# Routed loops ended at 23 and 39 tiles, gates carried in the rows, and new work lists in a four-layer transformer kernel

**Profile.** How to read it: one execution, slowest core, us unless ns; L and a number is a source line. 1 busy time by engine, 2 the same in 40 slices (tenths; PEclk the granted TensorE clock), 3 DMA queues, 4 the chain that set the end, 5 groups by cost and what they waited for, 6 DMA issues and landing times.

```text
span 853.6 us, 12648 instructions
## 1 busy us (share of the span) xinstructions
PE 671.0 (79%) x3729; PEld 441.4 (52%) x3729; DVE 590.9 (69%) x1857; ACT 302.7 (35%) x697; POOL 216.2 (25%) x225
## 2 busy tenths in 40 slices
PE   3788969789878999767689866779998982499990
PEld 2454535452342343235489634657765552499980
DVE  3576686967687777877545578388877686477673
ACT  4122313145324455433276254044152341144332
POOL 4210100301212032113334531023112237234431
PEclk9999999999989999985599755699999995699995
DMA  8999999400000000000121300000004001112216
GB/s 279 251 159 158 175 159 161 62 1 1 0 1 1 25 1 13 1 0 10 41 56 56 99 0 0 1 1 1 1 2 198 24 23 47 41 49 55 65 52 173
DMA packets 70360, 52.20 MB, mean 61 GB/s; under 512 B 5248, under 2 KB 67644, under 8 KB 70057
## 3 DMA queue, kind: packets, MB, share of 16 engines
q1 hardware_dynamic: 66729, 44.26, 27.8%
q0 software_dynamic: 3584, 7.37, 2.6%
HBM read 22.07 MB, written 29.55 MB: 60 GB/s over the span
## 4 chain that ended last, share of the span: by engine, by line
PE 44%; DVE 36%; issue 6%; ACT 3%; DMA 3%; DVEq 3%; POOL 2%; SPq 2%; POOLq 0%
PE pa L1889 5%; DVE x L692 5%; PE pa L532 5%; PE py L547 4%; PE td L582 4%; PE pa L1036 4%; DVE nmax L1366 4%; PE pa L515 3%; DVE g L730 3%; DVE shifted L732 3%; PE py L1898 3%; PE td L490 3%; DVE bn_st L628 2%; PE py L1047 2%; DVEq L1783 2%
## 5 line engine op out<-in xcount | busy, mean ns | idle before, releaser
L892 POOL TENSOR_TENSOR rstd_x<-var,mhalf 128x4 f32<-128x4 f32 x32 | 33.4, 1043 | 252.2 <-DVE var L635 252.2
L1753 POOL DMA_INDIRECT outputs<-qT,dest x64 | 63.8, 997 | 110.2 <-DVE dest L1836 95.5
L1889 PE MATMUL pa<-xnT,shifted 128*128 128x128 f32 x672 | 86.7, 285 | 1.5 <-DVE shifted L1793 0.8
L1889 PEld LDWEIGHTS pa<-xnT,shifted 128*128 128x128 f32 x672 | 82.9, 201 | 2.3 <-DVE shifted L1793 1.2
L1036 PE MATMUL pa<-qT,K 128*128 128x512 f32 (+1 forms) x160 | 76.8, 616 | 6.0 <-DVE x L692 5.2
L849 ACT ACTIVATE xn_rows<-x,shift_x,rstd_x 128x128 f32<-128x128 f32 x128 | 52.5, 484 | 70.3 <-POOL shift_x L894 70.3
L1161 ACT ACTIVATE prob<-pa,nmax 128x512 f32<-128x512 f32 (+1 forms) x80 | 54.5, 685 | 54.9 <-DVE nmax L1366 53.5
L866 ACT ACTIVATE prob<-pa 128x512 f32<-128x512 f32 (+1 forms) x96 | 49.2, 605 | 46.7 <-PE pa L532 46.7
L1366 DVE TENSOR_REDUCE nmax<-pa 128x1 f32<-128x512 f32 (+1 forms) x80 | 52.7, 685 | 17.3 <-PE pa L1036 16.7
L1793 DVE COPY shifted<-big 128x688 f32 (+1 forms) x72 | 36.8, 511 | 33.6 <-ACT prob L1861 13.6
L1898 PE MATMUL py<-shifted,prob 128*128 128x128 f32 x432 | 58.4, 279 | 1.5 <-DVE prob L1828 1.5
(11 more groups left out here) (232 smaller groups left out, 1249.2 us busy)
## 6 DMA issues: line engine op xcount, KB each, us to landing
...
outputs<-qT,dest POOLq DMA_INDIRECT x64, 2.4
```

The costliest lines, as they stand in the source:

```text
L1753: pool.indirect_dma_start(w.outputs[:, :], bass.IndirectOffsetOnAxis(ap=w.dest[:, j:j + 1], axis=0), w.tile_y[:, j, :], None).then_inc(s.y ...
L1889: mm = pe.matmul(w.pa[:, bank, i * P:(i + 1) * P], first[:, j, (half * nc + i) * P:(half * nc + i + 1) * P], w.tile_rowsT[:, j * P:(j + 1) ...
```

**Starting point.**

| what | value |
|---|---|
| time, median of 3 (lowest to highest) | 856.87 us (853.4 to 859.47) |
| profiled execution, its time and its span | 855.47 us, 853.6 us |
| busy PE, DVE, ACT, POOL | 671.0, 590.9, 302.7, 216.2 us |
| chain that ended last, by engine | PE 44%, DVE 36%, issue 6%, ACT 3%, DMA 3%, DVEq 3%, POOL 2% |
| mean granted clock of the profiled execution | 0.887 |
| PEclk, 40 slices of 21.3 us | 9999999999989999985599755699999995699995 |

**Reference program.**

```python
# x: 4 images x 512 tokens x 128, float32; ctx: 4 x 77 x 128; D = 128, 16 heads of 8
x = x + tanh(g_xattn[0]) * L0_xattn(layernorm(x), ctx, ctx, mask, ...)  # softmax attention over 77 keys
x = x + tanh(g_ffn[0])   * L0_ffn(layernorm(x), ...)    # 8 experts of 128x128, top 2
x = x + tanh(g_xattn[1]) * L1_xattn(layernorm(x), ...)  # two key sets, softmax over the queries (axis=1)
x = x + tanh(g_ffn[1])   * L1_ffn(layernorm(x), ...)    # top 1 of 8: y = w2.gelu(w1 x + b1) + b2, F = 512
x = x + tanh(g_xattn[2]) * L2_xattn(layernorm(x), ...)  # top 32 keys
x = x + tanh(g_ffn[2])   * L2_ffn(layernorm(x), ...)    # expert chosen by position
x = x + tanh(g_xattn[3]) * L3_xattn(ctx, ctx, layernorm(x), ...)
# last layer: top 2 of 8, F = 344
w, idx = top_k(x @ Ws + bs, 2); w = softmax(w)
y = (silu(x @ Wg[e]) * (x @ Wu[e])) @ Wd[e]
x = x + tanh(g_ffn[3]) * sum over the two of w * y
```

**Patch.**

- Both loops run one turn less, and a last turn of three tiles is written out behind them, without loads, transposes and weight copies for a next turn.
- A row in DRAM has 130 columns instead of 129: the gate stands in the last one. The loop multiplies y by the gate as it copies it out of PSUM, and the outputs are then added without a scale. A phase's scatters with two choices wait for the gates of their image.
- y leaves in two halves of two tiles, each with its own PSUM bank, its own copy and its own scatters; the last turn's second half is one tile.
- Behind the last loop SP loads the first choices' outputs and ACT the second choices'.
- In the attention over two key sets the reciprocals and the products with the values are made for four groups at once instead of two.
- ORDER_A and ORDER_C are new. ORDER_C has words C, each of which runs its digit plus one matmuls that nothing reads.

```diff
@@ -66,7 +66,9 @@
 AHEAD = 2
 ROWS_E = NB * T
 TILES_E = ROWS_E // P
-RW = P + 1
+RW = P + 2
+ROW_NO, ROW_GATE = P, P + 1
+HALF = UNROLL // 2
 TILES_ALL = (NE - 1) * TILES_E + TILES_3 + AHEAD * UNROLL
 OUT_ROWS = 2 * NB * T + UNROLL * P
@@ -96,20 +98,20 @@
 ORDER_A = words(
-    "P00 P01 P10 P02 P03 P11 P12 P13 N0 Q00 Q10 I00 I10 Q01 Q02 Q03 S00 S10 S20 Q11 S30 S01 A00 A10 A20 A30 Q12 Q13 "
-    "S11 J00 S21 S31 S02 J10 G00 S12 G10 A01 G20 A11 A21 E00 A31 E10 E20 E30 J01 B00 S22 S32 J11 G01 G11 A02 A12 G21 "
-    "B10 A22 E01 E11 E21 E31 B01 U00 A32 S03 J02 J12 S13 B11 G02 S23 G12 S33 U10 A03 G22 B20 A13 A23 A33 V00 U20 V10 "
-    "J03 B21 J13 E02 E12 V01 X00 X10 X20 E22 U01 X30 U11 E32 B02 X40 G03 X50 Y00 Y10 U21 Y20 G13 G23 Z00 Z10 V11 B12 "
-    "X01 Z20 E03 E13 U02 X11 X21 E23 Z30 U12 B22 L00 X31 X41 X51 L10 E33 V02 L20 Y01 L30 Y11 V12 U22 B03 B13 U03 X02 "
-    "B23 U13 X12 X22 R00 V03 U23 X32 V13 X42 X52 Y21 Y02 X03 Y12 R10 X13 Z01 Y22 Z11 X23 Z21 X33 X43 X53 R20 Z31 Z02 "
-    "Y03 L01 Y13 Z12 Y23 Z03 Z22 Z13 L11 Z23 Z32 L02 L21 L12 L31 Z33 L22 L32 L03 R01 L13 L23 R11 R02 L33 R21 R12 R03 "
-    "R22 R13 R23 ")
+    "P00 P01 P02 P10 P03 P11 P12 Q00 N0 I00 Q10 S00 S10 S20 I10 S30 P13 Q01 Q11 Q02 Q03 A00 A10 A20 S01 A30 Q12 S11 "
+    "J00 Q13 J10 S21 S31 G00 S02 G10 S12 G20 A01 A11 A21 E00 E10 A31 E20 J01 E30 J11 S22 G01 S32 G11 B00 A02 G21 B10 "
+    "A12 A22 A32 E01 E11 E21 E31 J02 S03 U00 B01 S13 J12 G02 B11 B20 S23 B21 S33 G12 U10 A03 G22 A13 A23 V00 A33 U01 "
+    "U20 E02 V10 J03 X00 V01 X10 J13 X20 U11 E12 X30 X40 X50 E22 Y00 Y10 E32 G03 G13 Y20 G23 B02 U21 V11 U02 B12 Z00 "
+    "B22 E03 Z10 X01 V02 Z20 E13 Z30 X11 U12 E23 L00 X21 X31 X41 L10 X51 E33 L20 B03 U22 Y01 B13 V12 L30 U03 X02 U13 "
+    "B23 X12 R00 V03 U23 V13 X22 Y11 X32 X42 X52 Y02 Y21 X03 Z01 Y12 X13 Y22 X23 Z11 X33 Z02 Z21 X43 X53 Z12 Z31 Y03 "
+    "Y13 R10 L01 Y23 Z03 Z22 Z13 L11 Z32 R20 Z23 L02 L21 L31 L12 Z33 L22 L03 R01 L32 L13 L23 R11 R02 L33 R21 R03 R12 "
+    "R13 R22 R23 ")
 ORDER_C = words(
-    "K0 K1 K2 K3 D00 D01 D10 F0 D02 Q00 D11 Q10 D12 H00 H10 Q01 Q11 Q02 M00 D03 H01 D13 M10 Q12 O00 H02 H11 O10 F1 "
-    "H12 G0 M01 E00 M02 E10 E20 E30 M11 B00 M12 O01 O02 B10 W0 O11 S00 G1 O12 S10 E01 Q03 Q13 G2 E11 S20 E21 S30 H03 "
-    "E31 A00 H13 A10 B01 A20 B11 E02 W1 M03 E12 S01 A30 E22 S11 M13 J00 O03 S21 E32 B02 J10 L00 S31 L10 O13 G3 A01 "
-    "E03 B12 A11 A21 E13 A31 E23 J01 W2 S02 E33 B03 B13 S12 S22 W3 J11 S32 S03 S13 L01 S23 A02 R0 A12 A22 T0 S33 A32 "
-    "L11 A03 A13 J02 A23 R1 J12 A33 L02 T1 L12 J03 J13 R2 L03 T2 L13 R3 T3 ")
+    "K0 K1 K2 K3 D00 D01 D10 D02 F0 Q00 D11 Q10 D12 H00 H10 Q01 Q02 Q11 M00 D03 C10 H01 M10 D13 C10 O00 Q12 H11 H02 "
+    "O10 H12 F1 G0 M01 E00 M02 E10 C10 E20 E30 B00 M11 M12 O01 B10 O02 W0 S00 O11 G1 S10 O12 Q03 E01 Q13 E11 C50 S20 "
+    "G2 E21 S30 H03 E31 A00 B01 H13 A10 A20 B11 M03 C00 W1 E02 E12 S01 A30 E22 J00 M13 S11 O03 S21 J10 E32 B02 L00 "
+    "O13 S31 G3 L10 A01 E03 A11 E13 A21 A31 B12 E23 W2 J01 S02 E33 B03 S12 B13 C20 S22 W3 S32 S03 S13 S23 J11 L01 "
+    "A02 A12 C00 R0 A22 T0 S33 A32 L11 A03 A13 J02 A23 R1 J12 T1 A33 L02 L12 J03 C40 C40 R2 T2 J13 L03 L13 R3 T3 ")
 FILLS_A = {"P0": 1, "P1": 1, "Q0": 1, "Q1": 1, "I1": 1, "G0": 1, "B0": 1, "U0": 1, "V0": 1, "V1": 1, "Y0": 1, "Z0": 1, "L0": 1, "L1": 1,
            "R1": 1}
...
@@ -593,6 +594,14 @@
             mm = pe.matmul(w.pa[0:n, 0, i * P:(i + 1) * P], w.sel1[:, c:c + n], values, start=True, stop=True)
         mm.then_inc(s.sel_full, 1)
         self.read_by(s.vals_ready, k + 1, 0)
+
+    def keep_busy(self, n):
+
+        pe, w = self.pe, self.w
+        if self.td.n:
+            pe.wait_ge(self.s.td_out, self.td.n)
+        for _ in range(n):
+            pe.matmul(w.td[:, :], w.identb[:, :], bcast(w.identb[:, :], 1, NT), start=True, stop=True)
     def ranks(self, hot):
@@ -807,18 +816,20 @@
         dve.sem_inc(s.table_ready, 1)
-    def take_outputs(self, k, loaded, choices):
+    def take_outputs(self, k):
         dve, w, c = self.dve, self.w, self.c
-        dve.wait_ge(loaded[k], 16 * choices)
-        for t in range(NT):
-            c.mark(dve.scalar_tensor_tensor(
-                w.x[:, k, t, :], w.prob[:, choices * k, t * P:(t + 1) * P], w.pick[:, 0, k, t:t + 1],
-                w.x[:, k, t, :], ALU.mult, ALU.add))
-        c.join()
-        if choices == 2:
-            dve.wait_ge(w.second_scaled, k + 1)
-            dve.tensor_tensor(w.x[:, k], w.x[:, k], tile4(w.prob[:, choices * k + 1, :]), ALU.add).then_inc(w.result, 1)
+        dve.wait_ge(w.outputs_loaded[k], 16)
+        c.link(dve.tensor_tensor(w.x[:, k], w.x[:, k], tile4(w.prob[:, k, :]), ALU.add))
+
+
+def add_outputs(dve, w):
+
+    for k in range(NB):
+        dve.wait_ge(w.outputs_loaded[k], 16 * 3)
+        dve.tensor_tensor(w.x[:, k], w.x[:, k], tile4(w.prob[:, 2 * k, :]), ALU.add).then_inc(w.first_added, 1)
+        dve.wait_ge(w.first_added, k + 1)
+        dve.tensor_tensor(w.x[:, k], w.x[:, k], tile4(w.prob[:, 2 * k + 1, :]), ALU.add).then_inc(w.result, 1)
 class Act:
@@ -900,8 +911,8 @@
             pool.wait_ge(cleared, 16)
         for j in range(s.choices):
             pool.wait_ge(s.pos_ready, k * s.choices + j + 1)
-            if j == 1:
-                pool.wait_ge(s.rows2_ready, k + 1)
+            if s.choices == 2:
+                pool.wait_ge(s.gates_in_rows, k + 1)
             src = w.xn_rows[:, k] if j == 0 else w.rows2[:, k % 2]
             for t in range(NT):
                 pool.indirect_dma_start(rows[:, :], bass.IndirectOffsetOnAxis(ap=w.pos[:, j, k, t:t + 1], axis=0),
...
@@ -1365,22 +1376,22 @@
             dve.wait_ge(s.att_full, u + 1)
             dve.tensor_reduce(w.nmax[0:n, u % 8:u % 8 + 1], w.pa[0:n, g, :], AX.X, ALU.max, negate=True).then_inc(s.max_ready, 1)
-        def values(i, g):
-
-            n, u = CUT2[i][1], (k * nc2 + i) * NG + g
-            es = w.esum[0:n, u % 8:u % 8 + 2]
-            dve.wait_ge(s.att_exped, u + 2)
+        def values(i):
+
+            n, u = CUT2[i][1], (k * nc2 + i) * NG
+            es = w.esum[0:n, u % 8:u % 8 + NG]
+            dve.wait_ge(s.att_exped, u + NG)
             c.link(dve.reciprocal(es, es))
-            dve.tensor_tensor(w.vs[0:n, u % 8:u % 8 + 2, :], w.V1[0:n, k % 2, g:g + 2, i, :], bcast(es, 2, GW),
-                              ALU.mult).then_inc(s.vs_ready, 2)
+            dve.tensor_tensor(w.vs[0:n, u % 8:u % 8 + NG, :], w.V1[0:n, k % 2, :, i, :], bcast(es, 2, GW),
+                              ALU.mult).then_inc(s.vs_ready, NG)
         if piece == 0:
             dve.wait_ge(s.vals1_ready, k + 1)
         for g in range(NG):
             if piece < nc2:
                 largest(piece, g)
-            if piece >= 1 and g % 2:
-                values(piece - 1, g - 1)
+            if piece >= 1 and g == 0:
+                values(piece - 1)
         if piece == nc2:
             dve.wait_ge(s.pv1_full, k + 1)
             dve.tensor_tensor(w.xnT[:, k], w.py[:, 0, :], w.qT[:, k], ALU.add).then_inc(s.o1_ready, 1)
...
@@ -1564,7 +1575,7 @@
         if k >= 2:
             act.wait_ge(s.rows2_scattered[k % 2], 16 * NT)
         act.activation(w.rows2[:, k % 2, :, 0:P], w.xn[:, k], ACT.Copy)
-        act.activation(w.rows2[:, k % 2, :, P:RW], w.xn_rows[:, k, :, P:RW], ACT.Copy, bias=float(NB * T)).then_inc(s.rows2_ready, 1)
+        act.activation(w.rows2[:, k % 2, :, ROW_NO:ROW_NO + 1], w.xn_rows[:, k, :, ROW_NO:ROW_NO + 1], ACT.Copy, bias=float(NB * T)).then_inc(s.rows2_ready, 1)
     def gates3(k):
         act.wait_ge(s.route_shifted, k + 1)
...
@@ -1687,12 +1698,13 @@
     def gates3(k):
-        e2, p1, p2 = w.g1[:, 4], w.pick[:, 0, k], w.pick[:, 1, k]
+        e2, p1, p2 = w.g1[:, 4], w.xn_rows[:, k, :, ROW_GATE], w.rows2[:, k % 2, :, ROW_GATE]
         dve.wait_ge(s.route_exped, k + 1)
         c.link(dve.tensor_scalar(p1, e2, 1.0, None, ALU.add))
         c.link(dve.reciprocal(p1, p1))
         c.link(dve.tensor_scalar(p1, p1, gate_col(w, 7), None, ALU.mult))
-        c.link(dve.tensor_tensor(p2, e2, p1, ALU.mult))
+        dve.wait_ge(s.rows2_ready, k + 1)
+        dve.tensor_tensor(p2, e2, p1, ALU.mult).then_inc(s.gates_in_rows, 1)
     def rows3(k):
         dve.tensor_tensor(w.both[:, :, :], w.hot[:, 0, k], w.hot[:, 1, k], ALU.add).then_inc(s.route_ready, 1)
@@ -1712,6 +1724,11 @@
 TURN_1 = [("H", 0), ("H", 1), ("H", 2), ("Y", 0), ("H", 3), ("T", 0), ("Y", 1), ("Y", 2), ("Y", 3)]
 TURN_3 = [("H", 0), ("H", 1), ("Y", 0), ("H", 2), ("Y", 1), ("H", 3), ("T", 0), ("Y", 2), ("Y", 3)]
+
+
+def last_turn(turn):
+
+    return [(name, j) for name, j in turn if name != "T" and j < UNROLL - 1]
 def loop_sync(sp, w, s, rows, turns, table_ready, scattered):
@@ -1735,35 +1752,42 @@
     sp.wait_ge(s.rows_turned, 1)
     sp.wait_ge(s.dest_taken, 1)
     load_turn(UNROLL)
-    with sp.Fori(0, turns) as it:
+    with sp.Fori(0, turns - AHEAD) as it:
         sp.wait_ge(s.rows_turned, it + 2)
         sp.wait_ge(s.dest_taken, it + 2)
```

(242 more changed lines are left out.)

11 lines of the change are left out of this document (6 added, 5 removed).

**After the run.** Faster: a run takes 2.8% less time than it did.

The changed kernel takes 832.32 us (median of 4, 831.02 to 834.56) against 857.54 us before: ratio 0.9724, 95% interval 0.97 to 0.9748, so 2.8% faster. The profiled execution has a span of 831.5 us.

What follows compares the result with a forecast made beforehand. The prediction took a long dependent chain over PE and DVE as the bound; gains of 6, 5, 1 and 6 us less 6 us lost made 12 us, so 845 us, 8 times in 10 between 827 and 860.

Steps and rivals of the forecast that it cites:

- the loops with the gates: Both routed loops and the scatters between them: 6 us and 5 us gained, 6 us lost to scatters waiting for gates.
- the scaling: Attention, four groups scaled at once: fewer reciprocals and products on DVE, but PE waits for four groups; 1 us gained.
- the lists: New order lists: fillers may lift the low clock behind the first loop, reordered steps may close waits; 6 us gained, open.
- the second loop: Third-stage loop and its end: 9 us saved at the end against 3 us lost in the turns, net 6 us gained.
- the gates in front of the second loop: Before the third-stage loop: the last image's eight scatters wait for gates listed behind the tile table; 6 us lost.
- Its turns: Third-stage loop: the first half's gate multiply and a cast delay a product PE awaits; 0.3 us a turn, 3 us in nine.
- The saving at the end: End of the third-stage loop: shorter last turn 2.2 us, earlier scatters 3.8, two load queues and plain adds some 3; 9 us.
- The first loop's stretch: End of the first-stage loop: earlier output loads give 4 us, simpler adds 1 us.
- The rival that was named: Fillers ahead of useful work and a worse first list cost 20 us, ending near 868 us; slower by over 1%: 0.19.

**Why the sum came out short and which steps failed.**

The forecast was 845 us with 827 to 860 as its range; measured were 832.32 us. The direction and the range held, the latter in part by luck: the loops with the gates missed by 9 us to one side, the scaling by 10 and the lists by 8 to the other. The sum did not hold in its parts: it took 6 us from the second loop, 5 us from the first, lost 6 us to the gates in front of the second loop, and gave 1 us to the group-wise scaling and 6 us to the lists.

**The main cause of the outcome is the first phase, 18.3 of 22.1 us between the two traces, and in it the place of the scaled values in VectorE's queue**, in the attention over two key sets. Put alone into the kernel before, the four-group scaling gave 844.24 us against 855.40, and the same place with the two-group operations kept, as many operations as before, gave 843.75 us against 856.42 (ratio 0.9844). The merged operations left behind the fourth maximum gave 859.95 us against 856.42 (ratio 1.0045). The scores of an image are handled in five pieces, and each piece in four groups of heads. Before, VectorE made the values of a piece's third and fourth group only behind all four maxima of the next piece, so TensorE's products, and in its queue the next scores, came late; from the first maximum to the last scaled value it was 3.3 us in one piece and is 1.5 us in the same piece with the new place. TensorE gains twice by it. It waits less, and it runs the products of all four groups together, each into its own 32 of the 128 output partitions, in 1.06 us, where two groups alone take 1.05 us: over the stage the products' busy time and their waits were 37.6 + 9.2 us before, 27.6 + 4.0 us with the new place alone and 20.9 + 23.3 us with the merging alone. The stage from its first scores to its last products is 172.2, 159.2 and 172.3 us long. The new list of the first phase is the second cause: alone it gave 847.74 us against 855.40 (ratio 0.9903). In the times up to the first routed tile, 6.7 and 10.5 us for the list and for the scaling add up to 17.2 of the 18.3 us. These are single traces, and three kernels with the same first phase reach that tile at 399.6, 400.8 and 402.4 us, so each is good to some 3 us.

**The step that failed: the scaling priced by operation counts.** It was priced at 1 us, as twenty reciprocals and twenty products saved against a longer wait for four groups. The diff also moved the call from `g % 2` to `g == 0`, and the forecast did not read that line as a move in a queue. The merging that it did price is worth nothing alone (859.95 us against 856.42). The Trainium skill's page "TensorE: Matmul & The Clock Gate", section "Architectural detail: the array is 16× 32×32, not 1× 128×128", calls ScalarE's and VectorE's queues strict FIFO. This case agrees: with the number of operations unchanged, the place in the queue alone moved the time by 12.7 us.

**Right in kind, mis-sized in reach: the gates in the rows.** The forecast saw that the last image's eight scatters must wait for gates behind the tile table, and took 6 us for it. For the last image alone that was right: from the last ranks' matmuls to its first scatter it was 3.1 us and is 9.3. In the changed kernel GpSimd idles 3.58 us of it, because its scatters for the image before end only at 701.20. But the same wait stands in front of every image's scatters, and holds up the normalisation that follows in GpSimd's queue. With the lists and the scaling of before, the loops, gates and halves together were 4 us slower (860.38 us against 856.42, ratio 1.0036), though both loops were shorter, and the phase between them took 266.7 us instead of 252.0. GpSimd idled 8.11, 5.87 and 2.59 us in front of the second, third and fourth image's scatters, before the change 2.33, 1.76 and 0.31. With each image's gates directly behind its ranks and the table behind the last gates, that kernel took 848.83 us against 857.93 (ratio 0.9894), the phase between the loops 256.9 us, and the last scatters started 9.05 us earlier. The two moves were made together, so their shares are open. So the loops and the gates, forecast to win 5 us together, lose 4 under the old lists: a miss of 9 us. The same section of that page of the Trainium skill calls GpSimd's queue strict FIFO too, for each of its Q7 processors. The trace agrees: no operation of GpSimd starts in the 8.11 us that the second image's first scatter waits for its gates, and the next image's normalisation starts right behind the last of these scatters, at 711.71.

**The lists gave more than 6 us.** The first one gave 7.7 us alone. The second is worth about 6 us in the changed kernel (ratio 0.9793 with the old one, 0.9724 with the new one), a rough size, as the times with the old list run from 834.17 to 842.85 us. Part of what it does is to bring an image's gates closer behind its ranks: GpSimd's waits for the second and third image's gates are 4.12 and 4.09 us with it, 8.11 and 5.87 without. The fillers are no proven part of it: without them the ratio is 0.9751 (0.9725 to 0.9778), overlapping with the changed kernel's. Moving only the first scores forward in the old list, 16 us earlier, made the kernel 6 us slower (861.53 us against 855.40), because the set-up of the position gates then came late on VectorE. In that set-up one operation over 128x32 values took 4.00 us, with an addition of GpSimd beside it; in the kernel before it took 3.04 us and with the new first list 0.19 us, so some of the list's 7.7 us may lie there. No run tests it.

**Terms that held.** The second loop with its end gave 3.7 + 1.9 = 5.6 us against a forecast of 6. Its turns are now 9.28 us (for instance the first matmuls of two turns at 787.93 and 797.21) against 9.05: 0.23 us more, 2 us in nine turns, where 0.3 and 3 were forecast. The saving at the end was smaller as well, 7.6 us instead of 9. The first loop's stretch gave 5.1 us up to the output loads and 4.1 us up to the first add behind them (68.3 us before, 64.2 after), where 5 were forecast. There one cost was not foreseen: the last tile's copy waits for scatters of the turn before, and the next phase's first matmuls wait with it, as PE's and VectorE's timeline after shows:

```profile
455.18 0.29 DVE L1859 TENSOR_TENSOR qT<-py,dest_f 128x128 f32<-128x128 f32 x1 [2.69 <-POOLq L1778]
455.39 0.14 DVE L1861 CAST dest<-dest_f 128x1 uint32<-128x1 f32 x1
455.52 0.71 PE L1460 MATMUL ta<-cT,sq 128*128 128x77 f32 x2 [2.63 <-DVE qT L1859]
```

**The sum as the runs have it.** First list -0.97%, scaling -1.36%, loops and gates with the old lists +0.36%, second list -0.70%: together -2.67%, measured -2.76%. The parts close the sum within their intervals; the second list's is a difference of two ratios.

The rival that was named, fillers and a worse first list costing 20 us together, did not come: the first list gained, and the fillers cost nothing that shows. Its 868 us were also added up wrongly; with 20 us lost in place of the 6 us gained, the forecast's own terms give 871 us.
